# Token rows of a routed layer carried to expert slots and back by indirect DMA instead of one-hot products

**Profiler page.** One profiled execution on the slowest core, in us unless ns is written; L12 is line 12 of the kernel. 1 busy time (PEld: TensorE's weight loads), 2 busy tenths in 40 slices (PEclk: granted clock), 3 DMA queues, 4 the chain that ended last, 5 costly groups with the idle time before them and its releaser, 6 DMA issues.

```text
span 3125.5 us, 47289 instructions
## 1 busy us (share of the span) xinstructions
PE 2838.5 (91%) x19210; PEld 2128.3 (68%) x19210; DVE 1547.5 (50%) x2295; ACT 1421.9 (45%) x1968; POOL 434.8 (14%) x329
## 2 busy tenths in 40 slices
PE   8999999999979697999999999989667867999997
PEld 5787787778757484878787888864222325778775
DVE  4423532442256543334423442346998174777666
ACT  3544654564444303334433443334443243666664
POOL 1000000000000001000000000000886204334310
PEclk9999999999999898999999999999888996999999
DMA  3101100110011303001101110010000203777774
GB/s 143 43 1 43 44 30 14 43 43 1 14 63 41 110 1 139 21 23 44 43 10 34 44 43 1 14 70 22 23 0 0 103 3 121 271 268 268 260 261 153
DMA packets 65306, 224.75 MB, mean 72 GB/s; under 512 B 8872, under 2 KB 9512, under 8 KB 54992
## 3 DMA queue, kind: packets, MB, share of 16 engines
q1 hardware_dynamic: 65120, 221.98, 19.9%
HBM read 219.80 MB, written 2.16 MB: 71 GB/s over the span
## 4 chain that ended last, share of the span: by engine, by line
PE 75%; DVE 13%; issue 5%; ACT 5%; DMA 1%; POOL 1%; DVEq 0%; SPq 0%; ACTq 0%; POOLq 0%
PE banks L496 19%; PE banks L484 15%; PE banks L2182 6%; PE banks L2206 5%; PE banks L504 5%; PE banks L539 5%; DVE banks L1688 3%; PE banks L864 2%; PE banks L554 2%; PE banks L1138 2%; DVE E_weighed L1697 1%; DVE A_ctx_lo L641 1%; PE banks L442 1%; PE banks L2158 1%; PE banks L1181 1%
## 5 line engine op out<-in xcount | busy, mean ns | idle before, releaser
L670 DVE TENSOR_REDUCE A_maxima<-A_probs 128x1 f32<-128x402 f32 (+1 forms) x192 | 128.5, 704 | 417.6 <-ACT A_probs L333 415.9
L2332 DVE TENSOR_TENSOR F_w_lo<-F_raw,F_w_hi 128x2048 fp32r<-128x2048 f32 x120 | 276.2, 2307 | 96.9 <-ACT F_w_hi L1976 96.6
L668 DVE CUSTOM_DVE_ANT_0 D_probs<-banks,D_score_bias 128x402 f32<-128x402 f32 (+1 forms) x192 | 131.4, 712 | 384.5 <-PE banks L504 298.5
L1976 ACT ACTIVATE F_w_hi<-F_raw 128x2048 fp32r<-128x2048 f32 x120 | 228.4, 1917 | 17.3 <-PE banks L2105 17.3
L1600 PE MATMUL banks<-E_weighed,ident 128*128 128x512 f32 x256 | 145.5, 719 | 69.5 <-POOL E_weighed L1450 51.1
L484 PE MATMUL banks<-A_ctx_hi,A_wk_hi 128*128 128x402 f32 x512 | 190.8, 373 | 1.2 <-DVE A_queriesT L700 1.2
L484 PE MATMUL banks<-D_ctx_hi,D_wk_hi 128*128 128x402 f32 x512 | 189.7, 370 | 0.0
L484 PE MATMUL banks<-A_ctx_hi,A_wk_lo 128*128 128x402 f32 x512 | 178.2, 348 | 0.0
L484 PE MATMUL banks<-D_ctx_hi,D_wk_lo 128*128 128x402 f32 x512 | 177.4, 346 | 0.0
L484 PE MATMUL banks<-A_ctx_lo,A_wk_hi 128*128 128x402 f32 x512 | 177.2, 346 | 0.0
L484 PE MATMUL banks<-D_ctx_lo,D_wk_hi 128*128 128x402 f32 x512 | 176.3, 344 | 0.0
(11 more groups left out here) (430 smaller groups left out, 6506.1 us busy)
## 6 DMA issues: line engine op xcount, KB each, us to landing
F_raw<-in_F_w_dram SPq DMA_DIRECT2D x120, 1024.0 KB, 4.9
A_ctx_raw<-in_ctx_dram SPq DMA_DIRECT2D x32, 804.0 KB, 4.4
D_ctx_raw<-in_ctx_dram SPq DMA_DIRECT2D x32, 804.0 KB, 4.4
C_w_raw<-in_C_w_qkv_dram SPq DMA_DIRECT2D x4, 1536.0 KB, 7.4
F_w_in<-in_F_w_in_dram SPq DMA_DIRECT2D x1, 3072.0 KB, 10.0
C_w_o<-in_C_w_o_dram SPq DMA_DIRECT2D x1, 2048.0 KB, 11.0
E_w_in_x<-in_E_w_in_dram SPq DMA_DIRECT2D x1, 2048.0 KB, 8.1
E_w_in_gate<-in_E_w_in_dram SPq DMA_DIRECT2D x1, 2048.0 KB, 13.3
```

Source lines behind the costliest of these rows:

```text
L668: ins = dve.tensor_tensor_reduce(dst, src, side, 1.0, NEG, ALU.add, ALU.max, mx)
L670: ins = dve.tensor_reduce(mx, m.p[:, j, t0:t0 + n], AX.X, ALU.max)
L1976: act.activation(m.whi[j][:, n % 2, :], m.raw[j][:, n % 2, :], ACT.Copy).then_inc(s[f"w{j + 1}_hi"], 1)
L2332: dve.tensor_tensor(m.wlo[j][:, n % 2, :], m.raw[j][:, n % 2, :], m.whi[j][:, n % 2, :].bitcast(F32), ALU.subtract).then_inc(s[f"w{j + 1}_ ...
```

**Timings so far.**

- median of 3 runs: 3126.76 us (3126.7 to 3131.03)
- profiled execution, its own time and its span: 3127.31 us, 3125.5 us
- mean granted clock of TensorE, of full speed: 0.96
- busy share of TensorE, VectorE, ScalarE, GpSimd: 91%, 50%, 45%, 14%
- slot positions written (line 2406): 2607.42 us
- first bias product of the block loop (line 2179): 2628.87 us
- last scatter product starts (line 2217): 3106.8 us
- first addition of the scattered rows (line 2461): 3107.27 us
- weight loads in the loop (line 1865), issue to landing: 4.9 us, 1 MB each

**Reference program.**

```python
S, B, D, H, E, K, F = (512, 4, 512, 16, 8, 2, 2048)   # names inside _L1_ffn_ref; src is (8, 64, 512) here
...
x = _ln(src + attn_out, ln1_g, ln1_b)
tok = x.reshape(-1, d)
logits = tok @ gate_w.T + gate_b
probs = jax.nn.softmax(logits, axis=-1)
topv, topi = jax.lax.top_k(probs, K)
topv = topv / jnp.sum(topv, axis=-1, keepdims=True)
combine = jnp.zeros_like(probs).at[jnp.arange(n_tok)[:, None], topi].set(topv)
moe_out = jnp.zeros_like(tok)
for e in range(E):
    h = jax.nn.relu(tok @ w1[e].T + b1[e]) @ w2[e].T + b2[e]
    moe_out = moe_out + combine[:, e:e + 1] * h
return _ln(x + moe_out, ln2_g, ln2_b)
```

**Patch.** The token rows are written to their slots in a DRAM buffer by eight indirect DMAs of 128 rows, and each block is loaded from there and turned by four transposes. The results of the first 14 blocks are stored to a second DRAM buffer without their weights, and fetched by eight indirect DMAs, two for each token tile; VectorE multiplies them with their weights and adds them. The last block still goes through a one-hot matrix, its transpose and eight products. Both DRAM buffers are cleared where they need it while the attention runs. The selector and the bias rows of the bias product have 128 rows in place of 64, with zeros from row 64 on. The split of the tokens is dropped; the turned block is split instead.

```diff
@@ -1751,7 +1728,11 @@
                 return stack.enter_context(nc.sbuf_tensor(f"F_{n}", shape, dt))
 
             m.t1 = sb("tok", [P, NT, D])
-            m.x = [sb(f"tok_{x}", [P, NT, D], F32R) for x in ("hi", "lo")]
+            m.x_rows = nc.dram_tensor("slot_rows_in", (MB * P, D), F32, kind="Internal").ap()
+            m.y_rows = nc.dram_tensor("slot_rows_out", (MB * P, D), F32, kind="Internal").ap()
+            m.xb = sb("rows_in", [P, 2, D])
+            m.ai = sb("row_of", [P, 2 * NT], I32)
+            m.wt = sb("weight_of", [P, 2 * NT])
             m.rows = sb("rows", [P, 5, D])
...
@@ -1845,6 +1830,10 @@
             sp.dma_start(m.b1[:], a["F_b1"]).then_inc(s["small_in"], 16)
             sp.dma_start(m.b2[:], a["F_b2"]).then_inc(s["small_in"], 16)
             sp.dma_start(m.wo[:], a["F_w_out"]).then_inc(s["w_out_in"], 16)
+            sp.wait_ge(s["zeroed"], 1)
+            sp.dma_start(m.x_rows.rearrange("(i p) d -> p i d", p=P), m.t1[:, 0:1, :].to_broadcast([P, MB, D]))\
+              .then_inc(s["x_zero"], 16)
+            sp.dma_start(m.y_rows[ROWS_OUT * P:, :], m.t1[:, 0, :]).then_inc(s["x_zero"], 16)
...
@@ -1864,6 +1853,17 @@
                     dst = dst.rearrange("p (c d) -> p c d", c=FB)
                 sp.dma_start(dst, src).then_inc(s[f"raw{j}_{n % 2}"], 16)
 
+            def block_in(i):
+
+                if i >= 2:
+                    sp.wait_ge(s["x_full"], i - 1)
+                sp.dma_start(m.xb[:, i % 2, :], m.x_rows[i * P:(i + 1) * P, :]).then_inc(s[f"block_{i % 2}"], 16)
+
+            def block_out(i):
+
+                sp.wait_ge(s["y_out"], i + 1)
+                sp.dma_start(m.y_rows[i * P:(i + 1) * P, :], m.yb[:, i % 2, :]).then_inc(s[f"y_stored_{i % 2}"], 16)
+
             weights(0, 0)
             weights(0, 1)
             sp.wait_ge(s["b1_out"], 1)
@@ -1873,6 +1873,14 @@
             for r in (0, 32):
                 sp.dma_start(m.b1r[r:r + ME, :], m.b1_rows.rearrange("(e c) p -> e (c p)", e=ME)).then_inc(s["b1_in"], 16)
             for n in range(MS):
+                if n == 1:
+                    sp.wait_ge(s["x_in"], 2 * NT * 16)
+                    block_in(0)
+                    block_in(1)
+                if n >= 2 and (n + 6) % 4 == 0 and (n + 6) // 4 < MB:
+                    block_in((n + 6) // 4)
+                if n >= 7 and (n - 7) % 4 == 0:
+                    block_out((n - 7) // 4)
                 if n + 2 == ME * NFB:
...
@@ -1888,6 +1896,7 @@
         def moe_gpsimd(pool, m):
             s = m.s
             enter(pool, LF)
+            pool.memset(m.t1[:, 0, :], 0.0).then_inc(s["zeroed"], 1)
...
+            pool.wait_ge(s["slots_known"], 1)
+            pool.wait_ge(s["x_zero"], 32)
+            for c in range(2 * NT):
+                pool.indirect_dma_start(m.x_rows, bass.IndirectOffsetOnAxis(m.ai[:, c:c + 1].bitcast(U32), 0), m.t1[:, c % NT, :], None)\
+                    .then_inc(s["x_in"], 16)
             pool.wait_ge(s["experts"], 1)
 
             def chosen(i):
 
                 if i >= 2:
                     pool.wait_ge(s["up_full"], NFB * (i - 1))
-                pool.tensor_scalar(m.bsel[0:64, i % 2, :], m.ef[0:64, i:i + 1].to_broadcast([64, P]), m.part[0:64, 1:2], None,
+                pool.tensor_scalar(m.bsel[:, i % 2, :], m.ef[:, i:i + 1].to_broadcast([P, P]), m.part[:, 1:2], None,
                                    ALU.is_equal).then_inc(s["bias_on"], 1)
                 pool.wait_ge(s["bias_on"], i + 1)
...
+            chosen(0)
+            chosen(1)
+            for k in range(2):
+                for t in range(NT):
+                    z = pool.tensor_scalar(m.hot[:, t, :] if k == 0 else m.hot2[:, t, :], m.lane[:],
+                                           m.lat[:, k * NT + t:k * NT + t + 1], None, ALU.is_equal)
+                z.then_inc(s["hot"], 1)
+            pool.wait_ge(s["hot"], 2)
+            pool.tensor_tensor(m.hot[:], m.hot[:], m.hot2[:], ALU.add).then_inc(s["hot"], 1)
+            for i in range(2, MB):
+                chosen(i)
+            pool.wait_ge(s["y_stored_0"], 16 * ((ROWS_OUT + 1) // 2))
+            pool.wait_ge(s["y_stored_1"], 16 * (ROWS_OUT // 2))
+            for t in range(NT):
                 for k in range(2):
...
+                    c = k * NT + t
+                    pool.indirect_dma_start(m.hold[:, k, t, :], None, m.y_rows, bass.IndirectOffsetOnAxis(m.ai[:, c:c + 1].bitcast(U32), 0))\
+                        .then_inc(s[f"y_back_{t}"], 16)
...
@@ -1999,30 +2004,31 @@
             for k in range(KC):
                 act.wait_ge(s["tok_full"], k + 1)
                 act.activation(m.HT[:, k, :], PB[:, k, :], ACT.Copy).then_inc(s["tok_cols"], 1)
-            for t in range(NT):
-                act.activation(m.x[0][:, t, :], m.t1[:, t, :], ACT.Copy).then_inc(s["tok_hi"], 1)
             act.wait_ge(s["gate_chain"], 3)
             act.activation(m.pr[:], m.pr[:], ACT.Exp).then_inc(s["gate_exp"], 1)
             act.wait_ge(s["b1_in"], 32)
             act.activation(m.b1s[:], m.b1r[:], ACT.Copy).then_inc(s["b1_split"], 1)
...
-                act.wait_ge(s["w_slots"], i // 2 + 1)
-                if i:
-                    act.wait_ge(s["scattered"], i)
-                act.activation(m.y[0][:], PB[:, Y_BANK, :], ACT.Copy, scale=m.ws[:, i:i + 1]).then_inc(s["y_hi"], 1)
+                if i == ROWS_OUT:
+                    act.wait_ge(s["w_slot"], 1)
+                    act.activation(m.y[0][:], PB[:, Y_BANK, :], ACT.Copy, scale=m.ws[:]).then_inc(s["y_hi"], 1)
+                    return
+                if i >= 2:
+                    act.wait_ge(s[f"y_stored_{i % 2}"], 16 * (i // 2))
+                act.activation(m.yb[:, i % 2, :], PB[:, Y_BANK, :], ACT.Copy).then_inc(s["y_out"], 1)
 
             for n in range(MS + 3):
-                for u, (step, *_) in enumerate(G_USES):
-                    if step == n - 1 and step >= 0 and G_BY_ACT[u]:
-                        gathered(u)
...
+
+            def block_turned(i):
+
+                pe.wait_ge(s[f"block_{i % 2}"], 16 * (i // 2 + 1))
+                if i:
+                    pe.wait_ge(s["x_lo"], i)
+                for k in range(KC):
+                    last = pe.transpose(PB[:, G_BANK, k * P:(k + 1) * P], m.xb[:, i % 2, k * P:(k + 1) * P], ident[:])
+                last.then_inc(s["x_full"], 1)
+
+            block_turned(0)
 
...
+                    pe.wait_ge(s["x_hi"], i + 1)
+                    pe.wait_ge(s["x_lo"], i + 1)
                     pe.wait_ge(s["bias_on"], i + 1)
                 if n == 0:
                     pe.wait_ge(s["b1_split"], 3)
                 if n:
                     pe.wait_ge(s["up_out"], n)
-                pe.matmul(PB[:, U_BANK, :], m.bsel[0:64, i % 2, :], m.b1s[:, q * FB * P:(q + 1) * FB * P], start=True, stop=False)
+                pe.matmul(PB[:, U_BANK, :], m.bsel[:, i % 2, :], m.b1s[:, q * FB * P:(q + 1) * FB * P], start=True, stop=False)
...
-            for n in range(MS + 3):
+            def last_uses(n):
+
+                if n == MS - 6:
+                    pe.wait_ge(s["x_lo"], MB)
+                    pe.wait_ge(s["hot"], 3)
+                    for t in range(NT):
+                        last = pe.transpose(PB[:, G_BANK, t * P:(t + 1) * P], m.hot[:, t, :], ident[:])
+                    last.then_inc(s["back_full"], 1)
+                if n == MS - 5:
+                    pe.wait_ge(s["back_done"], 1)
+                    for t in range(NT):
+                        last = pe.matmul(PB[:, G_BANK, 0:ME], m.hot[:, t, :], m.comb[:, t, :], start=(t == 0), stop=(t == NT - 1))
+                    last.then_inc(s["w_full"], 1)
+
...
+                for i in turned_in(n):
+                    block_turned(i)
+                last_uses(n)
+            pe.wait_ge(s["y_hi"], 1)
+            pe.wait_ge(s["y_lo"], 1)
+            for t in range(NT):
+                for x in range(2):
+                    last = pe.matmul(PB[:, t, :], m.back[:, t * P:(t + 1) * P], m.y[x][:], start=False, stop=(x == 1))
+                last.then_inc(s["scattered"], 1)
...
@@ -2350,10 +2345,6 @@
                                     m.gb[:].unsqueeze(1).to_broadcast([P, NT, ME]), ALU.add))
             gstep(dve.tensor_reduce(tot, m.pr[:], AX.X, ALU.max, negate=True))
             gstep(dve.tensor_tensor(m.pr[:], m.pr[:], over_experts(tot), ALU.add))
-            for t in range(NT):
-                dve.wait_ge(s["tok_hi"], t + 1)
-                dve.tensor_tensor(m.x[1][:, t, :], m.t1[:, t, :], m.x[0][:, t, :].bitcast(F32), ALU.subtract)\
-                   .then_inc(s["tok_lo"], 1)
...
+            dve.tensor_tensor(m.wt[:].rearrange("p (k t) -> p t k", k=2), m.t8[:, :, 0:2],
+                              rtwo.unsqueeze(2).to_broadcast([P, NT, 2]), ALU.mult)
+            gstep(dve.tensor_copy(m.ei[:], m.ef[:, ME:MB]))
+            dve.sem_inc(s["experts"], 1)
             dve.wait_ge(s["ct_full"], NT)
```

(187 more changed lines are left out.)

27 lines of the change are left out of this document (13 added, 14 removed).

**Predicted.** The prediction took TensorE's stream in the 60-step block loop as the bound, with some waits on weight DMA. From 3126.8 us, minus 83, plus 8, minus 2, plus 2 gave 3052 us, range 3030 to 3090 us.

**Outcome.** The edit saved 2.9% of the run time.

| | before | after |
|---|---|---|
| median | 3128.49 us (4 runs, 3126.70 to 3131.03) | 3038.45 us (4 runs, 3030.65 to 3042.59) |
| ratio, 95% interval | | 0.9709 [0.9685, 0.9732] |
| span of the profiled execution | 3125.5 us | 3040.8 us |
| start of the last layer | 2443.43 us | 2448.92 us |
| from there to the first bias product | 185.4 us | 181.4 us |

The kernel is 90 us faster. The four stretches add up to the 84.7 us between the spans: +5.5 in layers that the change does not touch, -4.0, -88.1, +1.9. All of the gain is in the block loop.

What follows compares the result with a forecast made beforehand.

Steps and rivals of the forecast that it cites:

- That TensorE was the limit: Loop of 60 steps over expert blocks: TensorE is always busy, so work leaving its stream leaves the time; together 83 us.
- Gather and slot-weight products: Block loop: 28 groups of eight gather products leave TensorE, 26 us, and nearly all slot-weight products, 12 us.
- scatter products: Block loop: TensorE loses 14 of 15 scatters at 1.93 us each, 27 us.
- Turning the blocks: Block loop: turning a block costs four transposes, as turning the slots did; no change in time.
- The bias product, the first term that was mis-sized: Block loop: 128 rows instead of 64 remove delays behind the bias product, about 0.3 us per step, 18 us.
- The DMA, the second term that was mis-sized, and the larger step that failed: Block loop: steps of about 6.2 us need an estimated full 359 GB/s; TensorE sometimes waits for weights, 8 us in all.
- From the layer's start to the first bias product: Before the loop: indirect stores, load and transposes equal the one-hot path they replace; the dropped token split saves 2 us.
- The end: After the loop: four more row additions on VectorE than the scatter hides, adding about 2 us.
- The route to slower: Indirect DMAs: each of 16 holds the path 6 us more than allowed, giving about 3147 us; slower had chance 0.04.

**Why the prediction was right in its direction and a little short in its size.**

The main cause: TensorE set the pace of the 60 steps over the expert blocks, and the change took work and gaps out of its stream. The loop fell from 478.0 to 389.9 us, and the kernel from 3128.49 to 3038.45 us (ratio 0.9709, interval 0.9685 to 0.9732). The forecast was 3052 us, 14 us too high; the gain came out 15 us larger than forecast.

That TensorE was the limit. The prediction took this from windows in which it was busy for all of every 50 us. With 14 of the 15 scatters left out of the kernel before, its time fell from 3131.38 to 3104.86 us and its loop by 25.6 us, for 27 us of products: shown. Gather and slot-weight products were not left out in a run of their own; what they are worth is read from the two traces. Put together by the distance from one product to the next, the loop lost 27.2 us of scatter products, 27.3 of gather products and 12.5 of slot-weight products; the prediction had 27, 26 and 12. Turning the blocks was said to cost as much as turning the slots did. The distances give 8.3 us before and 5.2 for the blocks with 0.4 for the last one's slots, 2.7 less. But these four figures hold parts of the two terms below, the gap ahead of the narrow bias product and steps at a lower clock. Against the kernel before with the 128-row selector, which has neither, the kernel after lost 25.9, 26.2, 11.9 and 0.4 us, 64 in all, and the prediction had 65.

The bias product, the first term that was mis-sized. The prediction put it at 18 us, 0.3 in each of 60 steps. With the 128-row selector alone in the kernel before, the loop fell by 23.8 us; with the 64-row selector alone put back in the kernel after, it grew by 20.5 us. Other waits and a changed clock are mixed into both; the distances around the bias product alone changed by 22.3 us in each of the two, so the term was about 4 us short. What the prediction read was right, that the 64-row product holds up the products behind it, and the traces show that the loads of weights do not run under the products there. But there were three gaps and the prediction counted two: 0.43 and 0.33 us behind the narrow product, and also the 0.32 ahead of it, with 0.23 the normal distance. That makes 0.39 us in this place, and 0.37 on the average of the 60 steps. The Trainium skill, TensorE: Matmul & The Clock Gate, section LDWEIGHTS, says that the time of a weight load does not depend on the number of rows. The trace agrees: 0.18 us for 64 rows and 0.19 for 128. What differs is when the load starts. The Trainium skill, TensorE: Matmul & The Clock Gate, Part 3, The mechanism, says in one line that a load overlaps running products only where the row groups differ, and in another that a load into the background weight buffer is pulled ahead too. In this trace loads of 128 rows run under products of 128 rows (load and product both start at 2679.50 us), so the measurement decides against the first line; the second fits it. Why the load of 64 rows and the one behind it start late is not shown.

The DMA, the second term that was mis-sized, and the larger step that failed. The prediction took off 8 us for waits of TensorE on weights, since the new step and an estimated full speed of 359 GB/s gave the same 6.2 us. In the loop after, the DMA share was indeed 0.95 to 1.00 in windows of 40 and 50 us, at 348 to 359 GB/s. But TensorE waited only 0.8 us at the start of the loop, 0.3 in the middle, and 2.6 in its last steps, where the kernel before had 1.7 already. So about 2 us came back, not 8. A share of 0.99 was not yet the limit of the loop. With the bias product left out, the DMA moved 365 GB/s and the loop fell by 13.2 of the 13.8 us that 60 distances of 0.23 are; with half of the first weight's loads taken away as well, it fell by 1.7 more. Only when the stream was cut by a further 0.92 us a step did the loop nearly stop falling, at 372.4 us in one run: there the share was 1.00 at 370 GB/s, TensorE waited 30.4 us in all on weights, and ScalarE waited 33.0 us of 200 on the loads. The loads set the pace there, by the rate of the DMA or by the round trip of the two buffers of each weight, which no run separates. The loop of the kernel after is 17.5 us longer than that. The Trainium skill, DMA: Bandwidth & Descriptors, Specifications, gives about 358 GB/s from HBM for a core; the loop after lies at that figure, yet 365 and 370 GB/s were measured when more was asked. The Trainium skill, HBM Reference, Specifications (TRN2), says that a core streaming alone measures well above its share, and the trace agrees, with 370 GB/s where only one core ran.

Before and behind the loop the terms held within 2 us. From the layer's start to the first bias product 4.0 us were won, against 2 forecast: the slot positions were ready 3.1 us earlier, and the eight indirect stores with the load behind them took 0.9 us less than the one-hot rows and gather products that they replaced. The end grew by 1.9 us, against 2 forecast. The route to slower, 16 indirect DMAs that hold the path for 6 us more each (96 us, which gives 3148 us and not the 3147 stated), did not come: a store took GpSimd 0.96 us as a rule and 3.07 at most, and VectorE added the fetched rows without a wait.

Some 4 us of the loop's gain are the clock, a term that the prediction did not have. In the kernel before, the granted clock was 0.98 in three windows of 100 us from 2750 us on, and three steps took 10.9 to 11.0 us where their like took 9.5. At 2892 us the distance of the same products went from 0.23 to 0.43 us for some 3 us, and from 2893 to 2895 us the granted clock was 0.50, the lower level of 1.2 GHz. All three steps stand right behind a group of 16 products of eight columns, the slot-weight products, which took 1.84 us. With the scatters left out the loop had three such steps again. After, and with the wide selector alone, the windows inside the loop show 1.00. That the eight-column products cause it is not shown: the kernel with the wide selector had them too, and kept 1.00.

So of the 15 us by which the gain was larger than forecast, 6 are waits on weights that did not come, 4 the bias product, 4 the clock and 2 the stretch before the loop, and scatter, gather and slot-weight products together were worth 1 less.

The 5.5 us by which the last layer began later in the profiled execution after lie in code that was not changed; that execution is also the slowest of the four after, 3042.59 us. The times of after spread over 12 us, and the size of the forecast's error is no finer than a few microseconds.

**What to carry to other kernels.**

Where one engine is busy in every window of a loop, take the distances between the starts of its products, not their durations, multiply by how often they come, and look at the gaps on both sides of an odd-shaped product. A gather by one-hot products costs TensorE time that an indirect DMA of 128 rows gives back for about 1 us of GpSimd, if the rows are fetched while other work runs. A DMA share near 1 does not say that the loads already set the pace: here it stood at 0.99 while TensorE did. Look at what the engine behind the loads waits for.

**What the runs showed of the hardware that was not expected.**

- In this loop a product of 64 rows between products of 128 cost 0.37 us more, on average, than one of 128 rows with zeros, though its weight load is as short.
- The DMA share read 0.98 to 1.00 at 355, 365 and 370 GB/s. The landing of 1 MB told them apart at first: a median of 5.9 us in the kernel after, 7.5 us without the bias product, and still 7.5 where the loads set the pace.
- One indirect DMA of 128 rows of 2 KB cost GpSimd 0.96 us as a rule (three of the 16 took 2.35 to 3.07 us) plus 0.30 to the next one, and it landed a median of 2.7 us after its issue when storing and 4.6 when fetching.
